# Sandwich layer on one core: the attention's input normalised by ScalarE a tile ahead, an own order for the first tile, the last tile closed in halves

## The chip, the cores and the metric

The kernel runs on one core of one Trainium2 chip. The metric is device time in microseconds (us) for one execution. The core has five engines with a queue of instructions each: TensorE (PE, products and transposes), VectorE (DVE), ScalarE (ACT), GpSimd (POOL) and SyncE (SP, which here only starts transfers). They wait for one another by semaphores.

## What is computed

Two residual blocks on 8 sequences of 1024 tokens of width 128, in float32. Attention has no softmax: scores are multiplied by a decay of 0.96875 per token of distance, causal.

```python
def _L0_attn_ref(x, Wq, bq, Wk, bk, Wv):
    q = jnp.einsum('bsh,oh->bso', x, Wq) + bq
    k = jnp.einsum('bsh,oh->bso', x, Wk) + bk
    v = jnp.einsum('bsh,oh->bso', x, Wv)
    D = decay_mask(seq_len, GAMMA, x.dtype)
    scores = jnp.einsum('bqh,bkh->bqk', q, k) * D[None]
    return jnp.einsum('bqk,bkh->bqh', scores, v)
def _L0_ffn_ref(x, w1_w, w1_s, w2_w, w2_s, h1_w, h1_s, h2_w, h2_s, w3_w, w3_s):
    h = jax.nn.silu(_tlin(x, w1_w, w1_s)) * _tlin(x, w2_w, w2_s)
    h = jax.nn.gelu(_tlin(h, h1_w, h1_s), approximate=False)
    h = jax.nn.gelu(_tlin(h, h2_w, h2_s), approximate=False)
    return _tlin(h, w3_w, w3_s)
x = x + _layernorm(_L0_attn_ref(_layernorm(x), ...))
x = x + _layernorm(_L0_ffn_ref(_layernorm(x), ...))
```

`_tlin(x, w, s)` is `x @ w.T * s`; the hidden width is 512.

## The kernel before

A tile is 512 tokens: four chunks of 128. There are 16 tiles, two per sequence, written `(q, 0)` and `(q, 1)`; `t0` and `t1` are the first two. The second tile of a sequence takes over the first one's attention state, a sum of outer products that `state_chain` carries from chunk to chunk. `K = 4` is the hidden width in blocks of 128.

Every engine has its own hand-written order in one function per stage of the program: a prologue, `body` for the tiles 0 to 13 (the first two unrolled, the others in a hardware loop of two tiles a turn), `without_attention` for tile 14, `last_body` for tile 15, and a close. `body(tile)` interleaves four tiles: the two hidden layers of `tile`, the gated layer of the next (`ahead1`), the attention of the one after that (`ahead2`), and the last product, the norm and the residual of the one before (`behind`).

The steps of one tile, with the engine and the line where they record: DVE `x_stats` takes mean and variance of the input (L531, L538, L543); POOL `inverse_root` raises to the power -1/2 (L288); DVE `xs_normed` writes the normalised input `xs` in four pieces (L559); PE `xs_transposed` (L779), ACT `xsT_copied`; PE `queries` (L790), ACT `y_copied`; PE `outer_products` (L797), DVE `state_chain` (L570); PE `score_blocks` (L805), DVE `scores_masked` (L576); PE `retained` (L816, L818), ACT `r_copied` (L377); PE `values` (L826); DVE `attn_stats`, POOL root, DVE `residual1` (L590) gives `x1`; DVE `x1_stats`, POOL root, DVE `x2_normed` (L603); PE `x2_transposed` (L779), ACT `x2T_rounded` and DVE `x2T_low` split it into a high and a low part. Every product of the feed-forward part (L848) runs twice, with the high and with the low part of its input. `gated_layer` m = 0 to 3 feeds ACT `tanh_half`, DVE `silu_gate` and `silu_times`, ACT `silu_rounded`, DVE `ha_low` (L546). `hidden_layer(tile, m, layer)` feeds ACT `gelu` (L418, L420, computed twice: the full value and its rounded part), and POOL `gelu_low` for m = 0 to 2 (L294) or DVE for m = 3 subtracts to get the low part. `last_layer` is the product with w3, ACT `ffn_scaled` its scale (L387), PE `ffn_transposed`; DVE `ffn_stats`, POOL root, DVE `ffn_bias`, ACT `ffn_normed` (L393), POOL `residual2` (L302) and a store.

PE's order in `body` around the change is: hidden part 0 of layer 1, `last_layer(behind)`, hidden parts 1 and 2, `ffn_transposed(behind)`, `x2_transposed(ahead1)`, `xs_transposed(ahead2)`, hidden part 3, `queries`, `outer_products`, gated parts 0 and 1, and so on. There are two PSUM banks for hidden parts (`ps_h`), so part m waits until ACT has done part m - 2. ACT's order in `last_body` has `ffn_normed` of tile 14 between the first and the second `gelu` of the second hidden layer.

SP loads the inputs into two buffers, copies `x1` into one buffer `x1_late` for the second residual (`keep_x1`; it waits for POOL's `residual2` of the tile before), and stores the results. Its queue is in order.

Before the feed-forward part PE branches on a flag: if any weight has low bits, the products run in full float32, otherwise with rounded weights. ACT sums the low bits (`low_summed`), PE adds them over the partitions, DVE reduces them to one value (L739), and PE reads it and branches. `keep_warm` issues products whose result isn't used.

## Time and profile before

| | |
|---|---|
| median of 3 runs | 503.25 us (502.07 to 506.42) |
| the profiled execution | 502.17 us, of which the span of its instructions is 500.1 us |
| PE busy | 454.4 us (91% of the span), 2286 products |
| DVE busy | 386.5 us (77%), 1122 instructions |
| ACT busy | 311.3 us (62%), 536 |
| POOL busy | 218.0 us (44%), 188 |
| mean granted PE clock | 0.975 of 2.4 GHz |

Busy shares are averages over a prologue of about 60 us, 14 turns of the loop of about 28 us and a close of about 25 us, which have different limits. A PE that is busy counts products whose ends are modelled; what follows what is better read from their starts. The chain of work that ended last is put down to PE for 40% of the span, to issue for 22%, to DVE for 20% and to POOL for 11%.

### The profile page before, as it was taken

The page shows a single profiled execution, that of the slowest core. Times are in us where ns is not written, and L with a number is a line of the kernel's source. Part 1 is how long each engine was busy: PE and PEld are TensorE (multiplying, and loading weights), DVE is VectorE, ACT ScalarE, POOL GpSimd, SP SyncE. Part 2 cuts the span into 40 slices and gives each one's busy share as a digit, 9 for nine tenths or more (in the row PEclk, how much of TensorE's full clock was granted, in tenths as well). Part 3 has the DMA queues.
Part 4 walks back from the last instruction along what each step waited for, and adds up shares of the span by engine and source line. Part 5 has one row for each costly group of instructions (what it writes and reads, how often), then busy time and mean ns, then how long its engine had stood idle before and what let it go on. Part 6 is the DMA issues. An engine that isn't in the chain of part 4 may idle for free.

```text
span 500.1 us, 7918 instructions
## 1 busy us (share of the span) xinstructions
PE 454.4 (91%) x2286; PEld 366.7 (73%) x2286; DVE 386.5 (77%) x1122; ACT 311.3 (62%) x536; POOL 218.0 (44%) x188
## 2 busy tenths in 40 slices
PE   6837899999999999999999999999999999999873
PEld 5734687877778787877778687877778687877651
DVE  5438689797878789797878889788878889787423
ACT  4404566767667566767667576767657576767751
POOL 2310426264444536254444526354454626344442
PEclk9868899999999999999999999999999999999998
DMA  8010000200102010200202010100202020100001
GB/s 302 5 45 1 21 2 1 64 1 5 60 1 64 0 63 0 63 0 0 63 0 63 0 63 0 56 7 0 63 0 63 0 63 0 42 0 31 13 0 63
DMA packets 20241, 16.09 MB, mean 32 GB/s; under 512 B 1024, under 2 KB 17664, under 8 KB 19968
## 3 DMA queue, kind: packets, MB, share of 16 engines
q1 hardware_dynamic: 19936, 15.67, 9.7%
q10 hardware_dynamic: 288, 0.21, 0.2%
q8 instruction: 9, 0.15, 0.1%
q14 instruction: 8, 0.07, 0.0%
HBM read 7.48 MB, written 4.19 MB: 23 GB/s over the span
## 4 chain that ended last, share of the span: by engine, by line
PE 40%; issue 22%; DVE 20%; POOL 11%; ACT 5%; DMA 1%; POOLq 1%; DVEq 0%; ACTq 0%
PE ps_h L848 17%; PE ps_z L848 9%; POOL rstd L288 8%; DVE xs L559 7%; DVE stats L531 3%; PE ps_att L805 2%; PE ps_z L790 2%; ACT ha_hi L406 2%; PE ps_att L797 2%; POOL hc_lo L294 2%; DVE ha_lo L546 2%; PE ps_z L779 2%; DVE gate L614 2%; DVE h_a L620 2%; PE ps_att L816 1%
## 5 line engine op out<-in xcount | busy, mean ns | idle before, releaser
L418 ACT ACTIVATE h_g<-ps_h,scales 128x512 f32<-128x512 f32 x128 | 88.0, 688 | 73.7 <-PE ps_h L848 73.5
L288 POOL TENSOR_TENSOR rstd<-var_eps,neg_half 128x4 f32<-128x4 f32 x64 | 70.2, 1097 | 101.2 <-DVE var_eps L543 99.7
L848 PE MATMUL ps_h<-hb_hi,w_hi 128*128 128x512 f32 x256 | 102.6, 401 | 5.0 <-ACT hc_hi L420 5.0
L848 PE MATMUL ps_h<-ha_lo,w_hi 128*128 128x512 f32 x256 | 103.8, 405 | 1.7 <-DVE ha_lo L546 1.7
L848 PE MATMUL ps_h<-ha_hi,w_hi 128*128 128x512 f32 x256 | 103.2, 403 | 0.0
L848 PE MATMUL ps_h<-hb_lo,w_hi 128*128 128x512 f32 x256 | 100.0, 391 | 0.0
L294 POOL TENSOR_TENSOR hc_lo<-h_g,hc_hi 128x512 fp32r<-128x512 f32 x48 | 61.7, 1287 | 81.9 <-ACT hc_hi L420 81.9
L546 DVE TENSOR_TENSOR ha_lo<-h_a,ha_hi 128x512 fp32r<-128x512 f32 x64 | 62.6, 978 | 18.0 <-ACT ha_hi L406 18.0
L294 POOL TENSOR_TENSOR hb_lo<-h_g,hb_hi 128x512 fp32r<-128x512 f32 x48 | 61.7, 1297 | 11.3 <-ACT hb_hi L420 11.3
L848 PEld LDWEIGHTS ps_h<-ha_lo,w_hi 128*128 128x128 f32 x256 | 48.9, 191 | 17.9 <-DVE ha_lo L546 8.6
L848 PEld LDWEIGHTS ps_h<-hb_hi,w_hi 128*128 128x128 f32 x256 | 48.2, 188 | 14.9 <-ACT hc_hi L420 5.8
L406 ACT ACTIVATE ha_hi<-h_a 128x512 fp32r<-128x512 f32 x64 | 40.6, 635 | 25.9 <-DVE h_a L620 25.9
L848 PEld LDWEIGHTS ps_h<-ha_hi,w_hi 128*128 128x128 f32 x256 | 49.1, 192 | 10.3
L400 ACT ACTIVATE tanh_z<-ps_z,half_s 128x512 f32<-128x512 f32 x64 | 44.1, 689 | 19.8 <-PE ps_z L848 19.8
L848 PE MATMUL ps_z<-x2T_hi,w_hi 128*128 128x512 f32 x128 | 53.8, 420 | 2.6 <-DVE h_a L620 1.6
L848 PEld LDWEIGHTS ps_h<-hb_lo,w_hi 128*128 128x128 f32 x256 | 48.2, 188 | 9.2
L302 POOL TENSOR_TENSOR result<-ffn_n,x_late 128x512 f32<-128x512 f32 x15 | 19.4, 1291 | 79.7 <-ACT ffn_n L393 79.7
L848 PE MATMUL ps_z<-x2T_lo,w_hi 128*128 128x512 f32 x128 | 50.4, 393 | 0.0
L620 DVE SCALAR_TENSOR_TENSOR h_a<-gate,silu_s,ps_z 128x512 f32<-128x512 f32 x64 | 47.9, 748 | 2.3
L559 DVE TENSOR_SCALAR xs<-x_in,mean_var,rstd 128x127 f32<-128x127 f32 x64 | 46.3, 782 | 2.4 <-POOL rstd L288 0.6
L614 DVE SCALAR_TENSOR_TENSOR gate<-tanh_z,ps_z 128x512 f32<-128x512 f32 x64 | 43.4, 678 | 3.8 <-ACT tanh_z L400 3.7
L420 ACT ACTIVATE hc_hi<-ps_h,scales 128x512 fp32r<-128x512 f32 x64 | 43.7, 682 | 0.0
(103 smaller groups left out, 737.2 us busy)
## 6 DMA issues: line engine op xcount, KB each, us to landing
x_in<-in_x SPq DMA_DIRECT2D x16, 256.0 KB, 3.1
x_late<-x SPq DMA_DIRECT2D x16, 256.0 KB, 2.6
out<-result SPq DMA_DIRECT2D x15, 256.0 KB, 2.3
w_raw<-in_ffn_w SPq DMA_DIRECT2D x2, 1024.0 KB, 8.7
w_raw<-in_ffn_w SPq DMA_DIRECT2D x1, 512.0 KB, 5.7
w_raw<-in_ffn_w SPq DMA_DIRECT2D x1, 256.0 KB, 9.9
out<-result SPq DMA_DIRECT2D x2, 128.0 KB, 1.9
table<-in_table ACTq DMA_DIRECT2D x1, 193.5 KB, 2.9
```

The costliest lines, as they stand in the source:

```text
L288: nc.gpsimd.tensor_tensor(rstd[:, i, :], var_eps[:, i, :], neg_half[:], ALU.pow).then_inc(ln_rstd[i], 1)
L294: nc.gpsimd.tensor_tensor(lo[:, m, :], h_g[m][:], hi[:, m, :].bitcast(F32), ALU.subtract).then_inc(lo_done, 1)
L302: nc.gpsimd.tensor_tensor(result[b][:], ffn_n[:], x1_late[:], ALU.add).then_inc(result_done, 1)
L400: nc.scalar.activation(tanh_z[m % 2][:], z_bank(m, 0)[:], ACT.Tanh, scale=half_s1[:, m:m + 1]).then_inc(tanh_done, 1)
L406: nc.scalar.activation(ha_hi[:, m, :], h_a[m % 2][:], ACT.Copy).then_inc(ha_hi_done, 1)
L418: nc.scalar.activation(h_g[m][:], ps_h[m % 2][:], ACT.Gelu, scale=s_m).then_inc(done, 1)
L420: nc.scalar.activation(out[:, m, :], ps_h[m % 2][:], ACT.Gelu, scale=s_m).then_inc(hi_done, 1)
L546: nc.vector.tensor_tensor(out, full, hi.bitcast(F32), sub).then_inc(done, 1)
L559: last = nc.vector.tensor_scalar(xs[b][:, c, 0:P - 1], x_in[b][:, c, 0:P - 1], mean_var[:, 0, c, 0:1], rstd[:, 0, c:c + 1], sub, mult)
L614: nc.vector.scalar_tensor_tensor(gate[m % 2][:], tanh_z[m % 2][:], 1.0, z_bank(m, 0)[:], add, mult).then_inc(gate_done, 1)
L620: nc.vector.scalar_tensor_tensor(h_a[m % 2][:], gate[m % 2][:], silu_s[:, m:m + 1], z_bank(m, 1)[:], mult, mult).then_inc(silu_done, 1)
L848: return nc.tensor.matmul(out, w, half if exact else half.bitcast(F32), start=start, stop=stop)
```

## The change

The statistics of an attention input are taken in the `body` of a tile sooner (`ahead3` instead of `ahead2`), and so is POOL's root. A new DVE function, `xs_scaled_mean`, forms minus the mean times the root, and ACT's new `xs_normed` writes `xs` as scale times input plus bias, behind the first `gelu` of the next `body`. The loads move up in SP's queue, the stores back. The first tile gets a `first_body` on each engine: parts of t1's attention move from before the first hidden layer into it or behind the gated layer, the flag is formed and branched on sooner, the third gated part goes to the hidden layer's banks, and POOL takes over low parts. The loop covers the pairs 1 to 5, and pair 6 is unrolled. In the last tile the fourth part of the second hidden layer, the w3 product and everything behind run in two halves of 256 tokens, with `LAST_H`, `LAST_W` and `LAST_T` naming a bank per half; the norm of tile 14 there moves from ACT to DVE, behind the last `lo` part, POOL's root and `residual2` of tile 14 move behind the first two low parts, and DVE's result is one operation (`ffn_n` times root plus `x1_late`) instead of two.

The order of the tiles (`steps`, on every engine), and SP's queue in the loop:

```diff
-            body((0, 0))
+            first_body((0, 0))
             body((0, 1))
...
             with sp.Fori(1, TILES // 2 - 2) as q:
+                load((q + 1, 1))
                 keep_x1((q, 0))
-                load((q + 1, 1))
+                store((q - 1, 1))
+                load((q + 2, 0))
+                keep_x1((q, 1))
                 store((q, 0))
-                keep_x1((q, 1))
-                load((q + 2, 0))
-                store((q, 1))
```

POOL: `inverse_root`, `body`, the prologue (it now also forms three of the first tile's four `ha_lo`), and the last tile:

```diff
+                if i == 0:
+                    wait(pool, xs_done, count(before(tile)))
...
                 inverse_root(ahead1, 2)
-                inverse_root(ahead2, 0)
                 gelu_low(tile, 0, 1)
+                if not is_number(tile, TILES - 3):
+                    inverse_root(after(ahead2), 0)
                 gelu_low(tile, 1, 1)
...
+            inverse_root((1, 0), 0)
+            for m in range(K - 1):
+                pool.wait_ge(ha_hi_done, m + 1)
+                nc.gpsimd.tensor_tensor(ha_lo[:, m, :], h_a[m % 2][:], ha_hi[:, m, :].bitcast(F32), ALU.subtract).then_inc(ha_lo_done, 1)
...
+            for h in range(2):
+                part = slice(2 * h, 2 * h + 2)
+                pool.wait_ge(last_stats, 4 * h + 3)
+                nc.gpsimd.tensor_tensor(rstd[:, 3, part], var_eps[:, 3, part], neg_half[:, part], ALU.pow).then_inc(last_rstd, 1)
```

ACT: the new function, its place in `body`, the last hidden part, the prologue:

```diff
+            def xs_normed(tile):
+                q, b = tile
+                wait(act, xs_bias, count(tile) - 2)
+                wait(act, r_ps, count((q - 1, b)))
+                for c in range(CHUNKS):
+                    last = nc.scalar.activation(xs[b][:, c, 0:P - 1], x_in[b][:, c, 0:P - 1], ACT.Identity,
+                                                bias=neg_mr[:, 0, c:c + 1], scale=rstd[:, 0, c:c + 1])
+                last.then_inc(xs_done, 1)
...
                 gelu(tile, 0, 1)
+                xs_normed(ahead2)
+                ffn_scaled(behind)
...
+                act.wait_ge(w3_ps, TILES - 1)
+                wait(act, *low_done(1, tile, K - 1))
+                for h in range(2):
+                    act.wait_ge(h2_ps, count(tile, K) + h)
+                    nc.scalar.activation(h_g[K - 1][:, half(h)], LAST_H[h][:, half(h)], ACT.Gelu, scale=s_m).then_inc(gelu2_done, 1)
+                    nc.scalar.activation(hc_hi[:, K - 1, half(h)], LAST_H[h][:, half(h)], ACT.Gelu, scale=s_m).then_inc(hc_hi_done, 1)
...
             x2T_rounded(t0)
+            xs_normed((1, 0))
             tanh_half(t0, 0)
```

DVE: the new function, the first half of its `first_body`, `body`, a piece of the last tile's close, the prologue:

```diff
+            def xs_scaled_mean(tile):
+                wait(dve, ln_rstd[0], count(tile))
+                nc.vector.scalar_tensor_tensor(neg_mr[:, 0, :], mean_var[:, 0, :, 0], -1.0, rstd[:, 0, :], mult, mult).then_inc(xs_bias, 1)
...
+            def first_body(tile):
+                ahead1, ahead2 = after(tile), after(after(tile))
+                attn_stats(ahead1)
+                residual1(ahead1)
+                x1_stats(ahead1)
+                x2_normed(ahead1)
+                state_chain(ahead2)
+                x2T_low(ahead1)
+                scores_masked(ahead2)
...
                 x1_stats(ahead1)
-                if finish:
-                    gelu_low(behind, K - 1, 2)
-                x_stats(ahead2)
+                gelu_low(behind, K - 1, 2)
+                if ahead3 is not None:
+                    x_stats(ahead3)
                 x2_normed(ahead1)
-                xs_normed(ahead2)
...
+                ffn_stats(behind)
                 x2T_low(ahead1)
+                if ahead3 is not None:
+                    xs_scaled_mean(ahead3)
                 state_chain(ahead2)
...
+                dve.wait_ge(result_done, TILES - 1)
+                for c in chunks:
+                    last = nc.vector.tensor_scalar(ffn_n[:, c, :], LAST_T[h][:, chunk(c)], mean_var[:, 3, c, 0:1], None, sub)
+                last.then_inc(last_stats, 1)
...
             state_chain(t0)
+            scores_masked(t0)
             xs_normed(t1)
-            scores_masked(t0)
             attn_stats(t0)
+            dve.wait_ge(flag_ps, 1)
+            nc.vector.reduce_sum(flag[0:1, :], ps_att[0][0:1, 0:len(PIECES)], axis=mybir.AxisListType.X).then_inc(flag_done, 1)
             state_chain(t1)
             residual1(t0)
             x1_stats(t0)
...
             x2_normed(t0)
+            x_stats((1, 0))
             x2T_low(t0)
-            attn_stats(t1)
+            xs_scaled_mean((1, 0))
```

PE: the first half of its `first_body`, what stands behind the branch, what stands before it, the last hidden part in halves:

```diff
+                def first_body(tile):
+                    ahead1, ahead2 = after(tile), after(after(tile))
+                    hidden_layer(tile, 0, 1)
+                    hidden_layer(tile, 1, 1)
+                    hidden_layer(tile, 2, 1)
+                    xs_transposed(ahead2)
+                    hidden_layer(tile, 3, 1)
+                    queries(ahead2)
+                    outer_products(ahead2)
+                    x2_transposed(ahead1)
+                    score_blocks(ahead2)
+                    gated_layer(ahead1, 0)
...
+                keep_warm(ps_z[0][0], 4)
+                x2_transposed(t0)
+                keep_warm(ps_z[0][0], 4)
+                gated_layer(t0, 0, queries_in_bank=False)
+                gated_layer(t0, 1)
+                gated_layer(t0, 2)
                 retained(t1)
-                x2_transposed(t0)
+                gated_layer(t0, 3)
                 values(t1)
...
+            retained(t0)
             xs_transposed(t1)
-            retained(t0)
-            keep_warm(ps_z[0][0], 2)
+            values(t0)
             queries(t1)
-            values(t0)
+            pe.wait_ge(low_sums_done, len(PIECES))
+            nc.tensor.matmul(ps_att[0][0:1, 0:len(PIECES)], ones[:], low_sums[:], start=True, stop=True).then_inc(flag_ps, 1)
             outer_products(t1)
             score_blocks(t1)
...
+                    for h in range(2):
+                        for k in range(K):
+                            part(LAST_H[h][:, half(h)], W_H2 + k * hidden + (K - 1) * P, hb_hi[:, k, half(h)], k == 0, False)
+                            last = part(LAST_H[h][:, half(h)], W_H2 + k * hidden + (K - 1) * P, hb_lo[:, k, half(h)], False, k == K - 1)
+                        last.then_inc(h2_ps, 1)
```

## Rows read from the trace of the kernel before

**Rows 1.** Busy by stretch: length, PE, PEld, DVE, ACT, POOL, clock, DMA, GB/s

```profile
44.00:48.00 4.00, 3.92 (x9) 2.32 (x9) 3.90 (x7) 2.30 (x4) 0.00 (x0) 0.57 0.01 4
255.36:283.65 28.29, 27.38 (x141) 22.11 (x141) 23.95 (x69) 18.95 (x33) 13.37 (x12) 1.00 0.09 28
```

**Rows 2.** Waits, whole run: who <- for whom: us, times, longest

```profile
PE ps_z L779 <- DVE xs L559: 11.6, 14, 1.3
```

**Rows 3.** Timeline, PE, loop: start, us, operation, idle before it

```profile
423.07 0.60 PE L779 MATMUL ps_att<-table,ffnT 128*128 128x128 f32 x4
423.50 0.60 PE L779 MATMUL ps_z<-table,x 128*128 128x128 f32 x4
424.88 0.66 PE L779 MATMUL ps_z<-table,xs 128*128 128x128 f32 x4 [0.78 <-DVE xs L559]
```

**Rows 4.** Timeline, DVE, POOL and ACT, the same turn

```profile
414.65 1.12 DVE L590 SCALAR_TENSOR_TENSOR x<-ps_att,rstd,x_in 128x128 f32<-128x128 f32 x4
418.90 0.86 DVE L531 BATCH_NORM_STATS2 stats<-x_in 128x6 f32<-128x128 f32 x4
420.53 1.11 DVE L603 TENSOR_SCALAR x<-x,mean_var,rstd 128x128 f32<-128x128 f32 x4
421.77 3.06 DVE L559 TENSOR_SCALAR xs<-x_in,mean_var,rstd 128x127 f32<-128x127 f32 x4
...
418.46 1.38 POOL L288 TENSOR_TENSOR rstd<-var_eps,neg_half 128x4 f32<-128x4 f32 x1 [2.27 <-DVE var_eps L543]
421.71 2.52 POOL L294 TENSOR_TENSOR hb_lo<-h_g,hb_hi 128x512 fp32r<-128x512 f32 x2
...
419.58 0.69 ACT L387 ACTIVATE ffnT<-ps_z,scales 128x512 f32<-128x512 f32 x1 [0.97 <-PE ps_z L848]
421.44 0.69 ACT L418 ACTIVATE h_g<-ps_h,scales 128x512 f32<-128x512 f32 x1 [1.17 <-PE ps_h L848]
431.49 1.50 ACT L393 ACTIVATE ffn_n<-ps_att,neg_mr,rstd 128x128 f32<-128x128 f32 x4
```

**Rows 5.** Timeline, the start, DVE and PE

```profile
13.29 2.47 DVE L559 TENSOR_SCALAR xs<-x_in,mean_var,rstd 128x127 f32<-128x127 f32 x4
22.47 0.89 DVE L531 BATCH_NORM_STATS2 stats<-ps_att 128x6 f32<-128x128 f32 x4 [6.11 <-PE ps_att L826]
28.55 0.14 DVE L739 TENSOR_REDUCE flag<-ps_att 1x1 f32<-1x4 f32 x1
29.78 1.11 DVE L603 TENSOR_SCALAR x<-x,mean_var,rstd 128x128 f32<-128x128 f32 x4 [0.49 <-POOL rstd L288]
...
33.02 0.77 PE L816 MATMUL ps_h<-scores,xs 128*128 128x128 f32 x2 [7.81 <-issue]
36.56 1.06 PE L779 MATMUL ps_z<-table,x 128*128 128x128 f32 x4
39.13 0.47 PE L848 MATMUL ps_z<-x2T_hi,w_hi 128*128 128x512 f32 x1 [0.36 <-DVE x2T_lo L546]
76.22 0.39 PE L848 MATMUL ps_h<-ha_hi,w_hi 128*128 128x512 f32 x1
```

**Rows 6.** Timeline, the end, PE, POOL and DVE

```profile
486.58 0.50 PE L848 MATMUL ps_h<-hb_hi,w_hi 128*128 128x512 f32 x1 [3.21 <-ACT hc_hi L420]
494.56 1.02 POOL L288 TENSOR_TENSOR rstd<-var_eps,neg_half 128x4 f32<-128x4 f32 x1 [5.36 <-DVE var_eps L543]
496.90 0.75 DVE L773 TENSOR_TENSOR result<-ffn_n,x_late 128x256 f32<-128x256 f32 x2
```

**Rows 7.** Timeline, DVE, the stage without attention

```profile
448.18 2.08 DVE L603 TENSOR_SCALAR x<-x,mean_var,rstd 128x128 f32<-128x128 f32 x4 [0.90 <-POOL rstd L288]
```

**Rows 8.** Transfers: the loads (line 236), the page's copies

```profile
DMA to landing us min/median/max: 2.5/3.1/4.1
x_late<-x SPq DMA_DIRECT2D x16, 256.0 KB, 2.6
```

**Rows 9.** Chain that ended last: eight products of 512 columns

```profile
256.01 1.83 PE ps_h L848 x8
```

More of the change, by code:

```diff
@@ L221, in chunk, with half @@
             return slice(c * P, (c + 1) * P)
[L223 to L224 removed]
+        def half(h):
+            return slice(h * 2 * P, (h + 1) * 2 * P)
         def parts_of(i):
@@ L435, in body @@
                 tanh_half(ahead1, 1)
-                if finish:
-                    ffn_normed(behind)
+                ffn_normed(behind)
                 silu_rounded(ahead1, 0)
@@ L521, in _ @@
             silu_rounded(t0, 3)
-            steps(body, without_attention, last_body, act.Fori)
-            ffn_scaled(LAST)
+            steps(first_body, body, without_attention, last_body, act.Fori)
+            for h in range(2):
+                act.wait_ge(w3_ps, TILES + h)
+                nc.scalar.activation(ffnT[:, half(h)], LAST_W[h][:, half(h)], ACT.Identity, scale=scales[:, S_3:S_3 + 1]).then_inc(ffnT_done, 1)
         @block.vector
@@ new lines, in first_body @@
+            def first_body(tile):
+                ahead1, ahead2 = after(tile), after(after(tile))
+                attn_stats(ahead1)
[5 more added lines that the diff above has]
+                scores_masked(ahead2)
+                gelu_low(tile, K - 1, 1)
+                silu_gate(ahead1, 0)
+                silu_times(ahead1, 0)
+                x_stats(after(ahead2))
+                silu_gate(ahead1, 1)
+                silu_times(ahead1, 1)
+                ha_low(ahead1, 0)
+                xs_scaled_mean(after(ahead2))
+                ha_low(ahead1, 1)
+                silu_gate(ahead1, 2)
+                silu_times(ahead1, 2)
+                ha_low(ahead1, 2)
+                attn_stats(ahead2)
+                silu_gate(ahead1, 3)
+                silu_times(ahead1, 3)
+                residual1(ahead2)
+                ha_low(ahead1, 3)
@@ L699, in last_body @@
                 ffn_stats(behind)
-                ffn_bias(behind)
-                gelu_low(tile, K - 1, 2)
+                dve.wait_ge(hc_lo_done, count(tile, K - 1, K - 2))
+                dve.wait_ge(hc_hi_done, count(tile, K, K - 1))
+                lo_part(hc_lo[:, K - 2, :], h_g[K - 2][:], hc_hi[:, K - 2, :], hc_lo_done)
+                for h in range(2):
+                    dve.wait_ge(hc_hi_done, count(tile, K) + h)
+                    lo_part(hc_lo[:, K - 1, half(h)], h_g[K - 1][:, half(h)], hc_hi[:, K - 1, half(h)], hc_lo_last)
+                dve.wait_ge(ln_rstd[3], count(behind))
+                dve.wait_ge(result_done, count(before(behind)))
+                for c in range(CHUNKS):
+                    last = nc.vector.tensor_scalar(ffn_n[:, c, :], ps_ffn[:, chunk(c)], mean_var[:, 3, c, 0:1],
+                                                   rstd[:, 3, c:c + 1], sub, mult)
+                last.then_inc(ffn_n_done, 1)
             nc.vector.memset(neg_half[:], -0.5).then_inc(consts_done, 1)
@@ L853, in gated_layer @@
                         wait(pe, x2T_lo_done, count(tile))
-                    wait(pe, silu_done, count(tile, K, m - 1))
+                    if m != 2 or not is_number(tile, 0):
+                        wait(pe, silu_done, count(tile, K, m - 1))
                     for i, column in enumerate((W_1, W_2)):
@@ new lines, in last_body @@
+                    pe.wait_ge(ffnT_done, count(before(tile)))
+                    for k in range(K - 1):
+                        pe.wait_ge(hc_hi_done, count(tile, K, k + 1))
+                        wait(pe, *low_done(2, tile, k))
+                        for h in range(2):
+                            part(LAST_W[h][:, half(h)], W_3 + k * P, hc_hi[:, k, half(h)], k == 0, False)
+                            last = part(LAST_W[h][:, half(h)], W_3 + k * P, hc_lo[:, k, half(h)], False, False)
@@ new lines, in last_body @@
+                    for h in range(2):
+                        k = K - 1
+                        pe.wait_ge(hc_hi_done, count(tile, K) + h)
+                        pe.wait_ge(hc_lo_last, count(tile) + h)
+                        part(LAST_W[h][:, half(h)], W_3 + k * P, hc_hi[:, k, half(h)], False, False)
+                        last = part(LAST_W[h][:, half(h)], W_3 + k * P, hc_lo[:, k, half(h)], False, True)
+                        last.then_inc(w3_ps, 1)
+                    for h in range(2):
+                        pe.wait_ge(ffnT_done, count(tile) + h)
+                        for c in (2 * h, 2 * h + 1):
+                            last = nc.tensor.transpose(LAST_T[h][:, chunk(c)], ffnT[:, chunk(c)], table[:, C_IDENT:C_IDENT + P])
+                        last.then_inc(ffn_ps, 1)
```

198 lines of the change are left out of this document (110 added, 88 removed).

## The prediction

> **What bounds the kernel now.** I read the busy time by stretch first. One turn of the steady loop, from the transposes of one attention input to those of the next, lasts 28.29 us, and TensorE (PE) is busy for 27.38 of them at a granted clock of 1.00, the upper of its two levels (2.4 GHz); VectorE (DVE) is busy for 23.95, ScalarE (ACT) for 18.95, GpSimd (POOL) for 13.37 [rows 1]. So PE sets the pace, and only its pauses and the stretches at a low clock can be won. The waits over the whole run name the pause that comes once a turn: `xs_transposed` waits for DVE's `xs`, 14 times, 11.6 us in all [rows 2]. The timeline of one turn shows its inside. PE issues the transposes of `ffnT` at 423.07 and of `x2` at 423.50, 0.43 later; those of `xs` could have followed at 423.93 and start at 424.88, with 0.78 us printed as idle [rows 3]. DVE begins `xs` at 421.77, after `x_stats` (418.90) and `x2_normed` (420.53), and needs 3.06 us for four pieces, beside POOL's two subtractions from 421.71 on; `x2_normed`, four pieces of nearly the same shape without POOL beside it, takes 1.11 [rows 4]. What is late is thus a DVE operation on the order of one tile, slowed by POOL.
>
> The first and the last tile have other limits. At the start DVE forms the flag at 28.55 + 0.14, and PE's first product behind the branch on it comes at 33.02, so the branch takes 4.33 us; the first gated layer starts at 39.13 and the second tile's hidden layer at 76.22 [rows 5]. Between 44 and 48 us PE's mean granted clock is 0.57, near the lower level (1.2 GHz), after pauses of PE; from 51 to 55 there is a second such stretch [rows 1]. At the end PE stands for 3.21 us at 486.58, because ACT does the `gelu` that frees the bank only after `ffn_normed` of the tile before; then statistics, root, normalisation and sum follow for the whole tile, one behind the other, until 497.65, and the span ends 2.45 later [rows 6].
>
> **The change, loop.** There are 13 turns of `body` after the first tile, 1 to 13. In each the change removes DVE's four `xs` pieces (3.06) and the wait behind them. Gain per turn: between 0.78, the idle time printed, and 0.95 (424.88 less 423.93); I take 0.9, as start times, not modelled ends, count for what follows. 13 x 0.9 = 11.7 us, at most 12.4. It is kept only if nothing else is late at 423.93:
> - ACT's four pieces. The row nearest in shape is `ffn_normed`, 1.50 us for four [rows 4]. In ACT's order they stand behind `gelu(tile, 0, 1)` and before `ffn_scaled`. There ACT idles for 0.97 before `ffnT` (419.58) and 1.17 before the next `gelu` (421.44) [rows 4]: 2.14 us for 1.50. `ffn_scaled` moves by 1.50 - 0.97 = 0.53, ends at 420.8 and has until 423.07. `gelu(tile, 1, 1)` doesn't move. Cost nothing; without that cover 1.50 per turn. `xs_bias` is ready a turn ahead, so ACT doesn't stand on it.
>  The Trainium skill (ScalarE: Activation LUTs, Rules for kernel authors) wants additions and multiplications on VectorE rather than ScalarE. By that rule the move costs 1.50 - 1.11 = 0.39 us a tile, 5 us in 13 turns, instead of gaining 11.7; the rows here don't bear it out while POOL is at work (3.06 against 1.50). What it would do here is rival 3.
> - DVE's new `xs_scaled_mean` on 128x4, as `ffn_bias`, stands in the room that `xs` leaves. Cost nothing, with 3.06 us of cover.
> - `x2_normed` becomes the last thing DVE owes before the transposes. POOL's first subtraction now follows the root directly: 418.46 + 1.38 = 419.84, and 1.26 (half of 2.52) more is 421.10 [rows 4]. A DVE piece that meets it stands until it ends: in the stage without attention `x2_normed` beside one such subtraction took 2.08 instead of 1.11 [rows 7]. So `x2_normed` ends at 421.1 + 0.3 for a variance held with it (estimate) + 1.11 = 422.5 at worst, and PE wants it at 423.50: slack 1.0.
> - The load of `x_in` is now needed a tile sooner. It can go out when `residual1` has freed the buffer, 414.65 + 1.12 = 415.77; landing takes 3.1 us in the median (2.5 to 4.1) [rows 4, 8], so 418.9, and `x_stats` starts at 418.90. No wait in the median, 1.0 at the maximum, which the slack takes. SP's new order puts each load ahead of the copy and the store that wait for POOL's result, so nothing that waits stands before it; the stores come later by a place, and nothing waits for them before the end.
> - POOL's added wait on `xs_done` (due at 420.1 by ACT's place, asked for at 421.1): nothing; behind it stand the second and third subtraction, whose inputs come later. The unrolled turns are the same instructions: nothing.
> If the slack is eaten in part, half of the term is left: 6.
>
> **Start.** `scores_masked(t0)` now goes before `xs_normed(t1)`, which took 2.47 us from 13.29 on, beside POOL's weight rounding [rows 5]. So `scores_masked` runs from 13.3 to 14.0 (estimate: 0.7 for 512 columns, as ACT's `gelu` of [rows 4]), and `retained(t0)`, which waited for it behind those 2.47 us, runs before `xs(t1)` is there: 14.0 + 2.47 = 16.5. The transposes of `xs(t1)` add 0.66 [rows 3], `values(t0)` 0.9 (half of the 1.83 that eight products of twice its work take [rows 9]): 18.0. Before, DVE began `attn_stats(t0)` behind `values(t0)` at 22.47 and ended `x2_normed(t0)` at 29.78 + 1.11 = 30.89 [rows 5]. These 8.4 us still follow: 26.5. The flag is now formed inside them, behind statistics of 1.63 (420.53 - 418.90 [rows 4]), and PE reaches it when queries, outer products and scores of t1 are through, some 2.5 us after 18.0: at 20.5. The branch ends at 20.5 + 4.33 = 24.8, under DVE's chain, where before it stood alone. From the transposes of `x2` to the first gated layer it was 39.13 - 36.56 = 2.57 [rows 5], so now 29.1; `x_stats((1,0))`, 1.63, fits beside it. Gain 10.0.
>
> From there to the second tile's hidden layer it was 76.22 - 39.13 = 37.1 us. PE's work in that stretch is about 28.3: a turn less its pause, 28.29 - 0.95, less w3 products and transposes of a tile behind, 1.83 + 0.43, plus 16 products of gated layer, 3.66 [rows 1, 3, 9], less 0.4 of small pauses. The other 8.8 were pauses and low clock. The new order moves `retained(t1)` and `values(t1)` into the stretch, 2.7 us. Its pauses, estimated from durations: 1.0 before the fourth gated layer (two gates and two products of 0.7 each behind ACT's four `xs` pieces), 1.1 for POOL's and DVE's last `ha_lo`, 0.6 for `state_chain`: 2.7. Low clock: between none and two stretches like that from 44 to 48, each 4 x (1 - 0.57) = 1.7; I take 2.5, since the branch still makes a pause of 4 us. 28.3 + 2.7 + 2.7 + 2.5 = 36.2: gain 0.9. The start together 11 us; from 8 (low clock ahead of the branch too, second part worse) to 13.
>
> **End.** PE's last hidden part starts at 486.58 - 3.21 = 483.4 instead of 486.58, as ACT has no `ffn_normed` there and the halves go to banks that are free [rows 6]. A `gelu` on half the columns costs between 0.37 (a quarter of 1.50) and 0.69 [rows 4]; I take 0.45, so ACT, done with the third at 484.6, ends its four at 486.4, DVE the last `lo` at 486.8, PE w3 at 487.1 and, after two halves of `ffnT`, the transposes at 488.3. Into this come three things that were done earlier: DVE normalises tile 14 (1.12, as four pieces from PSUM at 414.65 [rows 4], to 487.9); POOL adds it up (1.26, to 489.2), ahead of its roots; and SP's copy of `x1` waits for that sum, 2.6 to land [rows 8], 491.8. `residual2` is queued before the first root, and DVE's subtraction of the first half waits for its end. The second half's statistics follow, and its root (1.02 [rows 6]) ends near 492.2; the last sum near 493.3, instead of 496.90 + 0.75 = 497.65. Gain 4, from 2 (halves at the full price) to 5.
>
> **The sum.** 11 + 11.7 + 4 = 26.7. The profiled execution took 502.17 (span 500.1 and 2.07 around it): 475.5. The median shown is 1.08 above it: 476.5. The bounds give 503.25 - 30.4 = 472.9 and 503.25 - 16 = 487.2.
>
> **Rivals.**
> 1. The wait moves to `x2`. POOL's earlier subtraction holds DVE, `x2_normed` ends after 423.5, and PE waits there. For it: 2.08 in [rows 7]. Against: 1.0 of slack. With half of the gain left, 503.25 - 11 - 6 - 4 = 482; with none, 488. The Trainium skill (GPSIMD Engine Reference, Key points) states that POOL shares its SBUF interfaces with VectorE for instructions with two SBUF inputs or in a two-port mode; by that alone the collision is sure, and [rows 7] agree. Chance 0.13.
> 2. The start gives 4 instead of 11: the branch's pause lowers the clock for all that follows, and ACT, which does `xs((1,0))` before the first `tanh`, holds up the gates. For it: 0.57 in [rows 1]. Against: the flag's 8 us come off whatever the clock. 503.25 - 4 - 11.7 - 4 = 483.5. Chance 0.12.
> 3. ACT becomes late. If a piece from SBUF costs it more than 2.14 / 4 = 0.53, the next `gelu`, all of ACT behind it and PE's hidden part 3 move by the excess; at 0.77 (a quarter of DVE's 3.06) by 0.9 a turn, as much as was won: 503.25 - 15 = 488. Against: 1.50 for four in [rows 4]. The rule of the Trainium skill named above points this way. Chance 0.03.
> 4. Slower: `x_in` lands late. `x_stats` stands in DVE's order before `x2_normed`, and `x2_normed` and all of the gated layer queue behind it. Beyond the slack of 1.0 each microsecond costs 13. It turns the sign from 1.0 + 26.7 / 13 = 3.1 us beyond the median, a landing of 6.2; at 8, 13 x (8 - 4.1) = 51, so 503.25 - 26.7 + 51 = 527. Against: the longest landing of 16 is 4.1 [rows 8]. Chance 0.05; and 0.04 that a landing near 6 leaves it within 1%, at about 500.
>
> **How the numbers follow.** Forecast 476.5 with 0.63. Faster by over 1%, about what a measurement of this kernel can tell from no change: 0.63 + 0.13 + 0.12 + 0.03 = 0.91; within 1% 0.04; slower 0.05. The range from 471 to 486 holds the forecast's bounds with the spread of the runs, and rivals 1 and 2 at their likelier prices.
>
> **What would show it.** Loop: PE's wait for `xs` gone, a turn of 27.4, no new PE wait for `x2` or DVE wait for `x_in`. Start: the first product behind the branch near 25, the first gated layer near 29, the second tile's hidden layer near 65. End: no pause of 3 us before the last hidden part, and the last sum some 10 us after that part starts, where it was 11.1 and 3.2 of waiting. A turn that stays at 28, a gated layer after 33, or a wait of `x_stats` for a DMA would make it wrong.

## The result: 473.76 us, 0.941 of before

The changed kernel takes 473.76 us in the median (473.00 to 473.98), the kernel before in the same comparison 503.14 (502.07 to 506.42): ratio 0.941, 95% interval 0.938 to 0.945. Predicted were 476.5 us, with a range from 471 to 486. The profiled execution took 473.64, its span 471.8.

Busy time of the changed kernel over the span, then by stretch (length, PE, PEld, DVE, ACT, POOL, clock, DMA, GB/s):

```profile
PE 448.1 (95%) x2306; PEld 365.9 (78%) x2306; DVE 359.9 (76%) x1085; ACT 330.2 (70%) x591; POOL 220.9 (47%) x191
```

```profile
28.00:32.00 4.00, 4.00 (x14) 3.32 (x13) 0.97 (x3) 2.68 (x6) 1.01 (x1) 0.50 0.00 0
44.00:48.00 4.00, 4.00 (x23) 3.15 (x21) 2.70 (x11) 3.24 (x6) 3.48 (x3) 1.00 0.22 66
264.76:292.01 27.25, 27.13 (x142) 22.24 (x141) 21.96 (x66) 20.45 (x38) 13.50 (x12) 1.00 0.09 29
```

The turn is 27.25 us where [rows 1] had 28.29 (in the mean of 13 turns 27.27 and 28.25). PE does the same work in it, with 0.12 us without work instead of 0.91. From 36 to 72 us the granted clock is at its upper level; the stretch at 0.57 of [rows 1] is gone, and a low clock stands earlier instead (0.50 from 28 to 32).

PE's waits over the whole run, the longest sums (who <- for whom: us, times, longest):

```profile
PE ps_h L949 <- DMA table<-in_table: 4.0, 1, 4.0
PE ps_z L949 <- issue: 3.4, 1, 3.4
PE ps_z L892 <- DVE x L667: 1.8, 2, 1.1
PE ps_h L961 <- ACT hc_hi L455: 1.7, 1, 1.7
```

The wait for `xs` of [rows 2] is gone, and none of PE's waits in this list comes more than twice. One turn, PE, ACT, DVE and POOL (start, us, operation, idle before it):

```profile
291.58 0.60 PE L892 MATMUL ps_att<-table,ffnT 128*128 128x128 f32 x4
292.01 0.60 PE L892 MATMUL ps_z<-table,x 128*128 128x128 f32 x4
292.45 0.60 PE L892 MATMUL ps_z<-table,xs 128*128 128x128 f32 x4
...
287.00 1.64 ACT L395 ACTIVATE xs<-x_in,neg_mr,rstd 128x127 f32<-128x127 f32 x4
...
287.42 0.87 DVE L595 BATCH_NORM_STATS2 stats<-x_in 128x6 f32<-128x128 f32 x4
288.85 0.80 DVE L607 TENSOR_SCALAR var_eps<-mean_var,eps_col,table 128x4 f32<-128x4 f32 x1
289.56 1.11 DVE L667 TENSOR_SCALAR x<-x,mean_var,rstd 128x128 f32<-128x128 f32 x4
...
288.33 1.29 POOL L303 TENSOR_TENSOR hb_lo<-h_g,hb_hi 128x512 fp32r<-128x512 f32 x1
```

The three transposes follow one another by 0.43 and 0.44 us; in [rows 3] the third came 1.38 behind the second. POOL's first subtraction now lies over DVE's variance (0.80 us instead of about 0.29), and `x2_normed` ends at 290.67, 1.3 ahead of its transposes.

**Where the 28.5 us of the profiled executions came from.** Landmarks are the transposes of `x2` in each turn, in the two profiles.

| stretch | before | after | gain | predicted |
|---|---|---|---|---|
| to the third tile's transposes | 84.51 | 74.00 | 10.51 | 11 |
| 13 turns behind them | 367.29 | 354.47 | 12.82 | 11.7 |
| from there to the span's end | 48.30 | 43.33 | 4.97 | 4 |
| around the span | 2.07 | 1.84 | 0.23 | 0 |

The start, as PE and DVE show it in the changed kernel:

```profile
20.12 0.14 DVE L841 TENSOR_REDUCE flag<-ps_att 1x1 f32<-1x4 f32 x1
24.26 1.16 PE L949 MATMUL ps_z<-table 128*128 128x128 f32 x8 [3.42 <-issue]
26.53 1.12 PE L892 MATMUL ps_z<-table,x 128*128 128x128 f32 x4 [1.11 <-DVE x L667]
29.21 0.77 PE L961 MATMUL ps_z<-x2T_hi,w_hi 128*128 128x512 f32 x1
64.83 0.40 PE L961 MATMUL ps_h<-ha_hi,w_hi 128*128 128x512 f32 x1
67.35 0.50 PE L961 MATMUL ps_h<-ha_lo,w_hi 128*128 128x512 f32 x1 [0.47 <-DVE ha_lo L610]
```

The branch still takes 4.0 us (20.26 to 24.26), but DVE's chain to `x2` runs beside it. The first gated layer starts at 29.21 (39.13 in [rows 5]) and the second tile's hidden layer at 64.83 (76.22). The gain of 11.39 there shrinks to 10.51 at 74.00: the product with the fourth `ha_lo` starts 0.89 later behind the hidden layer's first product than in the kernel before (2.52 us instead of 1.63), 0.47 of it printed as a wait.

The end, PE, POOL, DVE and SP:

```profile
459.86 0.28 PE L961 MATMUL ps_h<-hb_hi,w_hi 128*128 128x256 f32 x1
465.99 0.71 POOL L386 TENSOR_TENSOR rstd<-var_eps,neg_half 128x2 f32<-128x2 f32 x1
467.74 0.70 POOL L386 TENSOR_TENSOR rstd<-var_eps,neg_half 128x2 f32<-128x2 f32 x1 [1.04 <-DVE var_eps L872]
465.96 0.47 SPq L253 DMA_DIRECT2D x_late<-x  x1
468.37 1.14 DVE L884 SCALAR_TENSOR_TENSOR result<-ffn_n,rstd,x_late 128x128 f32<-128x128 f32 x4 [0.21 <-DMA x_late<-x]
```

No 3.21 us stand ahead of the last hidden part, and from its start to the end of the last sum it is 9.65 us (469.51 less 459.86) where [rows 6] give 11.07. The second half's root (to 468.44) and the copy of `x1` come at nearly the same moment.

### The profile page after: what moved, and what is told of

Its sections match the earlier page's. It is cut to its first block, busy times and chain, and to the rows that moved or that the text cites. A ratio compares the mean times of both kernels' runs of the same rounds, so it can differ in the third digit from the quotient of the medians.

```text
span 471.8 us, 7937 instructions
## 1 busy us (share of the span) xinstructions
PE 448.1 (95%) x2306; PEld 365.9 (78%) x2306; DVE 359.9 (76%) x1085; ACT 330.2 (70%) x591; POOL 220.9 (47%) x191
## 4 chain that ended last, share of the span: by engine, by line
PE 46%; DVE 30%; issue 13%; ACT 6%; POOL 2%; DMA 1%; DVEq 1%; ACTq 0%; POOLq 0%; SPq 0%
PE ps_h L961 24%; PE ps_z L961 9%; DVE stats L595 6%; DVE gate L678 5%; DVE h_a L684 4%; ACT ha_hi L441 4%; DVE ha_lo L610 4%; DVE x L654 3%; DVE mean_var L602 3%; PE ps_att L918 3%; PE ps_z L892 3%; PE ps_z L903 2%; PE ps_att L910 2%; DVE hc_lo L610 2%; PE ps_att L892 2%
## 5 line engine op out<-in xcount | busy, mean ns | idle before, releaser
L961 PE MATMUL ps_h<-hb_hi,w_hi 128*128 128x512 f32 (+1 forms) x256 | 101.9, 398 | 1.7 <-ACT hc_hi L455 1.7
L961 PE MATMUL ps_h<-ha_lo,w_hi 128*128 128x512 f32 x256 | 102.1, 399 | 1.2 <-DVE ha_lo L610 0.8
L961 PE MATMUL ps_h<-ha_hi,w_hi 128*128 128x512 f32 x256 | 101.8, 398 | 0.0
L961 PE MATMUL ps_h<-hb_lo,w_hi 128*128 128x512 f32 (+1 forms) x256 | 99.4, 389 | 0.0
L297 POOL TENSOR_TENSOR rstd<-var_eps,neg_half 128x4 f32<-128x4 f32 x63 | 69.0, 1094 | 63.7 <-DVE var_eps L607 60.6
L303 POOL TENSOR_TENSOR hc_lo<-h_g,hc_hi 128x512 fp32r<-128x512 f32 x47 | 60.7, 1291 | 78.2 <-ACT hc_hi L455 78.2
L610 DVE TENSOR_TENSOR ha_lo<-h_a,ha_hi 128x512 fp32r<-128x512 f32 x61 | 60.6, 993 | 18.3 <-ACT ha_hi L441 18.3
L435 ACT ACTIVATE tanh_z<-ps_z,half_s 128x512 f32<-128x512 f32 x63 | 43.4, 690 | 18.5 <-PE ps_z L961 17.8
L961 PEld LDWEIGHTS ps_h<-ha_hi,w_hi 128*128 128x128 f32 x256 | 48.1, 188 | 10.3 <-ACT ha_hi L441 0.4
L595 DVE BATCH_NORM_STATS2 stats<-ps_att 128x6 f32<-128x128 f32 x124 | 27.5, 284 | 25.4 <-PE ps_att L892 23.8
L455 ACT ACTIVATE hb_hi<-ps_h,scales 128x512 fp32r<-128x512 f32 x64 | 43.6, 681 | 0.0
```

Of the source, the lines that this page charges most:

```text
L297: nc.gpsimd.tensor_tensor(rstd[:, i, :], var_eps[:, i, :], neg_half[:], ALU.pow).then_inc(ln_rstd[i], 1)
L303: nc.gpsimd.tensor_tensor(lo[:, m, :], h_g[m][:], hi[:, m, :].bitcast(F32), ALU.subtract).then_inc(lo_done, 1)
L435: nc.scalar.activation(tanh_z[m % 2][:], z_bank(tile, m, 0)[:], ACT.Tanh, scale=half_s1[:, m:m + 1]).then_inc(tanh_done, 1)
L455: nc.scalar.activation(out[:, m, :], ps_h[m % 2][:], ACT.Gelu, scale=s_m).then_inc(hi_done, 1)
L595: last = nc.vector.bn_stats(stats[:, i, c, :], source(c))
L610: nc.vector.tensor_tensor(out, full, hi.bitcast(F32), sub).then_inc(done, 1)
```

## The experiments

All are timed against the kernel before; the changed kernel's ratio, to compare with, is 0.941.

### Is it ScalarE, the lookahead, or POOL's subtractions?

The theory of the prediction has two halves: DVE's `xs` is slow because POOL works beside it, and it is cured by moving it to ScalarE with statistics a tile sooner. Four runs take these apart. The first adds one wait to the kernel before, in POOL's `body`:

```diff
                 inverse_root(ahead2, 0)
+                wait(pool, xs_done, count(ahead2))
                 gelu_low(tile, 0, 1)
```

> The kernel before, with one wait more: POOL's first subtraction of a turn waits until DVE's xs is done. Theory A (DVE's four xs pieces take 3.06 us only because POOL's two subtractions hold them): xs takes about 1.1 us, is there before PE asks, and PE's wait for xs goes: 14 turns by 0.83 (what the waits of before list) to 0.95 us, so about 490.5 us, a turn of 27.4. Theory B (the pieces are slow by themselves or the statistics come too late for a tile two ahead, so that ScalarE or the lookahead is needed): xs stays near 3 us or PE still waits for it, 500 to 504 us.

Measured: 487.69 us, ratio 0.970 (0.967 to 0.974). DVE and POOL in one turn, then PE:

```profile
297.47 1.11 DVE L604 TENSOR_SCALAR x<-x,mean_var,rstd 128x128 f32<-128x128 f32 x4
298.71 1.11 DVE L560 TENSOR_SCALAR xs<-x_in,mean_var,rstd 128x127 f32<-128x127 f32 x4
300.62 0.89 DVE L532 BATCH_NORM_STATS2 stats<-ps_att 128x6 f32<-128x128 f32 x4 [0.80 <-PE ps_att L780]
...
297.64 1.04 POOL L288 TENSOR_TENSOR rstd<-var_eps,neg_half 128x4 f32<-128x4 f32 x1 [0.86 <-DVE var_eps L544]
299.98 3.77 POOL L294 TENSOR_TENSOR hb_lo<-h_g,hb_hi 128x512 fp32r<-128x512 f32 x3 [1.30 <-DVE xs L560]
```

```profile
300.41 0.60 PE L780 MATMUL ps_z<-table,x 128*128 128x128 f32 x4
300.85 0.60 PE L780 MATMUL ps_z<-table,xs 128*128 128x128 f32 x4
```

The same four pieces take 1.11 us instead of 3.06 once POOL stands aside, PE doesn't wait for them, and the 13 turns take 354.18 us, as in the changed kernel (354.47). One line gives the loop's whole gain, without ScalarE and without the lookahead. It came out below what was expected, as a turn gains 1.0 and not 0.83 to 0.95, and the first tile's turn 1.46.

The second moves `xs` to ScalarE in the kernel before, with the statistics where they were:

```diff
                 x2_normed(ahead1)
-                xs_normed(ahead2)
+                xs_scaled_mean(ahead2)
...
                 gelu(tile, 1, 1)
+                xs_normed(ahead2)
                 gelu(tile, 2, 1)
```

> The kernel before, with xs on ScalarE (behind the second gelu of the turn) but with statistics of the same turn as before. If the engine alone is enough, 490 to 491 us. If the lookahead is needed as well: the root of x comes at 421.6 in the turn shown, ScalarE gets to xs at 422.7 and ends it at 424.3, where PE asks at 423.93: the wait falls from 0.95 to about 0.45 a turn, 14 turns by 0.45, so about 496 to 497 us, and PE's wait names ScalarE.

Measured: 501.61 us, 0.997 (0.994 to 0.999). DVE, POOL, ACT and PE:

```profile
310.04 2.52 POOL L294 TENSOR_TENSOR hb_lo<-h_g,hb_hi 128x512 fp32r<-128x512 f32 x2
310.10 1.25 DVE L649 SCALAR_TENSOR_TENSOR neg_mr<-mean_var,rstd 128x4 f32<-128x4 f32 x1
...
311.39 1.64 ACT L369 ACTIVATE xs<-x_in,neg_mr,rstd 128x127 f32<-128x127 f32 x4 [0.37 <-DVE neg_mr L649]
...
313.09 0.66 PE L793 MATMUL ps_z<-table,xs 128*128 128x128 f32 x4 [0.68 <-ACT xs L369]
```

Nearly nothing is won. The bias that ScalarE needs is a DVE operation on four columns, 0.15 us elsewhere, and here it takes 1.25, to the end of POOL's first subtraction. The engine alone is no cure: the collision moves to the bias. I had expected 496 to 497, as I had costed the bias at its free price.

The third takes the changed kernel and puts the loop's `xs` back on DVE, behind `x2_normed`; the statistics stay a tile ahead:

```diff
                 gelu(tile, 0, 1)
-                xs_normed(ahead2)
...
                 x2_normed(ahead1)
+                xs_normed(ahead2)
...
-                if ahead3 is not None:
-                    xs_scaled_mean(ahead3)
```

> The changed kernel, with xs of the loop back on DVE behind x2_normed, the statistics still taken a tile sooner (lookahead alone). If ScalarE is what wins, PE waits for xs again as before, 0.9 a turn in 13 turns: 473.8 + 11.7, about 485 us. If what wins is that POOL's first subtraction now comes before x2_normed ends (POOL 288.33 to 289.62, x2_normed to 290.67 in the turn shown), xs runs from 290.8; with POOL's second subtraction at 291.30 holding its last pieces it ends near 292.0 to 293.1, where PE asks at 292.45: between 474 and 482 us.

> The lookahead alone once more, xs of the loop on DVE, now with a second buffer for the mean so that each tile is normalised with its own; the work is the same as in the first such run. If POOL's subtraction, which now lies under x2_normed, was the cause, it stays at 473 us, and ScalarE is not what wins; if the first run was fast for its shared buffer, 480 us or more.

Measured: 472.97 us, 0.940 (0.938 to 0.943), and with the second buffer 473.03, 0.938 (0.935 to 0.941). In the first of the two the one buffer for the mean is overwritten before `xs` reads it, so that `xs` subtracts the next tile's mean; the instructions are the same in number and size. DVE and POOL in the second:

```profile
289.22 1.11 DVE L667 TENSOR_SCALAR x<-x,mean_var,rstd 128x128 f32<-128x128 f32 x4
290.25 1.10 DVE L623 TENSOR_SCALAR xs<-x_in,mean_var,rstd 128x127 f32<-128x127 f32 x4
...
288.00 1.29 POOL L303 TENSOR_TENSOR hb_lo<-h_g,hb_hi 128x512 fp32r<-128x512 f32 x1
291.43 1.01 POOL L297 TENSOR_TENSOR rstd<-var_eps,neg_half 128x4 f32<-128x4 f32 x1 [2.15 <-DVE xs L623]
292.41 2.53 POOL L303 TENSOR_TENSOR hb_lo<-h_g,hb_hi 128x512 fp32r<-128x512 f32 x2
```

DVE does all of it in time, and the kernel is as fast as the changed one. POOL's root now waits for `xs` (the wait that the change put into `inverse_root`), so its next subtraction comes behind `xs`, and the first one comes before. So what wins in the loop is POOL's order against DVE's; the move to ScalarE is worth nothing here, and costs nothing.

The fourth is the kernel before with the loop's part of the change alone (`xs` on ACT, `x_stats(ahead3)`, POOL's and SP's order); start and last tile are the old ones:

```diff
                 gelu(tile, 0, 1)
+                xs_normed(ahead2)
...
-                x_stats(ahead2)
+                if ahead3 is not None:
+                    x_stats(ahead3)
                 x2_normed(ahead1)
-                xs_normed(ahead2)
```

> The kernel before, with the loop's part of the change alone (xs on ScalarE, statistics a tile sooner, SP's order), old start and old last tile. If the parts add up, the 13 turns' 12.8 us and the first tile's turn's 0.8 come off: about 490 us. If start and end gain only together with the loop, or the loop hides part of them, the result is off that by more than 2 us. Rival 1 of the prediction would show as PE waiting for x2 in each turn (496 or more).

Measured: 486.83 us, 0.969 (0.965 to 0.972), and 354.51 us for the 13 turns: the loop's gain stands by itself. The total is 3 below the 490 expected. Of the profiles' difference 1.46 lie in the first tile's turn and 1.7 ahead of it, and 0.9 are given back at the end, where the granted clock falls (more on this with the order of the last tile). But the first landmark, 36.56 in the kernel before, lies between 36.07 and 38.57 in three kernels here whose start is unchanged, so that a microsecond or two in the start of a single profile prove little.

### How much slack has the load, and how much ScalarE?

```diff
                 wait(sp, x1_done, count((q - 1, b)))
+                if not isinstance(q, int) or q > 1:
+                    wait(sp, ln_stats[2], count((q - 1, b), 3, 1))
```

The second of these two runs waits for the variance, `count((q - 1, b), 3)`.

> The changed kernel, with each load of the loop also waiting for the statistics (not the variance) of x1: the load goes out some 1.7 us later. By the prediction's account there is about 1.4 us before PE's transposes of x2 are late (x2_normed ends 290.67, PE asks at 292.01) and 0.2 between the landing and x_stats: the first 1.5 us cost nothing, the rest 13 us per us: 473.8 plus 0 to 4, so 474 to 478 us. If the load has no slack and every microsecond counts 13 fold: about 495. If x_stats does not matter to the path at all: 473.8 here and in the next run.

> As the run with the statistics, but the load waits for x1's variance, another 0.7 to 0.8 us later, about 2.4 us later than in the changed kernel. Slack of 1.5 and a slope of 13: 0.9 us late in 13 turns, 473.8 + 12, about 485 us, with DVE waiting for x_in and PE for x2. No slack: about 505. No effect: 473.8.

Measured: 474.02 us, 0.941 (0.936 to 0.945), and 482.71, 0.959 (0.954 to 0.963). DVE in the first, then DVE and PE in the second:

```profile
289.37 0.88 DVE L597 BATCH_NORM_STATS2 stats<-x_in 128x6 f32<-128x128 f32 x4 [1.53 <-DMA x_in<-in_x]
```

```profile
295.68 0.87 DVE L597 BATCH_NORM_STATS2 stats<-x_in 128x6 f32<-128x128 f32 x4 [2.37 <-DMA x_in<-in_x]
298.48 0.66 PE L894 MATMUL ps_z<-table,x 128*128 128x128 f32 x4 [0.53 <-DVE x L669]
```

DVE waits 1.53 us a turn for the load and it costs nothing; 0.84 more costs 8.7 us, 0.72 in each of the 12 turns that hold such a load. Rival 4 is a real mechanism: if each microsecond beyond the slack costs one in every turn, as the prediction had it, the slack is 1.65 us (2.37 less 0.72) instead of 1.0. The first run agrees: `x2_normed` ends there 0.22 ahead of its transposes (292.12 against 292.34), so a little more than 1.53 is free.

```diff
+                if twice:
+                    for c in range(CHUNKS):
+                        nc.scalar.activation(xs_again[:, c, 0:P - 1], x_in[b][:, c, 0:P - 1], ACT.Identity,
+                                             bias=neg_mr[:, 0, c:c + 1], scale=rstd[:, 0, c:c + 1])
                 for c in range(CHUNKS):
...
-                xs_normed(ahead2)
+                xs_normed(ahead2, twice=True)
```

> The changed kernel, with ScalarE doing the four xs pieces of the loop twice (the first four into a buffer that nothing reads): 3.3 us where 1.64 were. Rival 3 as the prediction put it (beyond a cover of 2.14 us the next gelu and PE's hidden part 3 move by the excess): 1.1 us a turn, 13 turns, about 488 us. If there is more slack behind it (in the turn shown the gelu would start at 290.9 instead of 289.95 and end near 292.1, while PE's hidden part 3 starts at 292.81): no change, 474 us.

Measured: 473.79 us, 0.940 (0.937 to 0.943). ACT in one turn:

```profile
286.78 1.64 ACT L397 ACTIVATE xs_again<-x_in,neg_mr,rstd 128x127 f32<-128x127 f32 x4
288.31 1.64 ACT L400 ACTIVATE xs<-x_in,neg_mr,rstd 128x127 f32<-128x127 f32 x4
289.86 0.67 ACT L427 ACTIVATE ffnT<-ps_z,scales 128x512 f32<-128x512 f32 x1
290.43 0.67 ACT L458 ACTIVATE h_g<-ps_h,scales 128x512 f32<-128x512 f32 x1
```

Twice the work on ScalarE costs nothing. Rival 3's limit of 2.14 us of idle time was no limit: the `gelu` behind is late too, and PE needs its bank only after the three transposes.

### The start and the end

The flag alone, in the kernel before (both steps move up; the lines that fall away at their later places are left out here):

```diff
             values(t0)
+            pe.wait_ge(low_sums_done, len(PIECES))
+            nc.tensor.matmul(ps_att[0][0:1, 0:len(PIECES)], ones[:], low_sums[:], start=True, stop=True).then_inc(flag_ps, 1)
             outer_products(t1)
...
             attn_stats(t0)
+            dve.wait_ge(flag_ps, 1)
+            nc.vector.reduce_sum(flag[0:1, :], ps_att[0][0:1, 0:len(PIECES)], axis=mybir.AxisListType.X).then_inc(flag_done, 1)
```

> The kernel before, with only the flag earlier: PE's product for it before outer_products of the second tile, DVE's sum behind attn_stats of the first. By the prediction's step the branch (4.33 us) then ends near 28.5, under DVE's chain; retained(t1) can start when scores_masked(t1) is there, near 29.3 instead of 33.02: 3.7 us off, about 499.4 us. If what holds the first gated layer is DVE's chain to x2 (30.89) and the low clock behind the pause, not the branch, less than 1.5 us comes off: 501.6 or more.

Measured: 499.97 us, 0.992 (0.989 to 0.996). PE:

```profile
28.34 0.80 PE L816 MATMUL ps_h<-scores,xs 128*128 128x128 f32 x2 [4.09 <-DVE scores L576]
```

PE waits for `scores` there and no longer for the branch (33.02 with 7.81 of issue in [rows 5]). The gain, 3.8 us by the medians (2.2 to 5.8 by the interval), is the one expected: a bit over a third of the start's term. The other parts of the start weren't taken apart.

The order of the last tile alone, in the kernel before:

```diff
-                gelu(tile, 0, 2)
-                ffn_normed(before(tile))
-                for m in range(1, K):
+                for m in range(K):
                     gelu(tile, m, 2)
+                ffn_normed(before(tile))
...
                 gelu_low(tile, 0, 2)
-                residual2(before(tile))
                 gelu_low(tile, 1, 2)
                 gelu_low(tile, 2, 2)
+                residual2(before(tile))
```

> The kernel before, with only the order of the last tile's turn changed: ScalarE does ffn_normed of the tile before behind all gelus, POOL its sum behind the subtractions; no halves. If the pause of 3.21 us is the order's and nothing else becomes late, 3.0 us comes off: about 500.2 us, and the halves are worth the other 2 of the 4.97 us that the end gained. If the copy of x1, which now goes out later, or the sums behind it then end the kernel, less than 1.5 comes off: 501.7 or more.

Measured: 498.84 us, 0.989 (0.984 to 0.995): 4.9 us by the medians, an interval from 2.7 to 8. In the profile the stretch from the last transposes of `x2` to the end is 45.1 us (497.5 less 452.39) instead of 48.3: 3.2 for the order. What is left of 4.97, 1.8, is put down to the halves and the shorter close; no run has these alone.

The pause that the order removes can cost more than its 3.21 us. The four microseconds behind its end, in the kernel before and in the run with the early flag, whose last tile is the same (length, PE, PEld, DVE, ACT, POOL, clock, DMA, GB/s):

```profile
486.58:490.58 4.00, 3.96 (x15) 2.73 (x15) 0.56 (x1) 2.37 (x4) 2.62 (x3) 1.00 0.38 131
482.44:486.44 4.00, 4.00 (x9) 3.15 (x10) 0.00 (x0) 1.28 (x3) 2.61 (x3) 0.50 0.38 131
```

In the second, the pause of 3.22 us is followed by the lower clock level, nine products run where fifteen did, and the stretch to the end is 50.5 us instead of 48.3. Of the five profiles with the old end, two have 48.3 us and a clock of 1.00 here (the kernel before and POOL's wait), three have 49.2 to 50.5 and 0.50 to 0.64 (the loop alone, `xs` on ScalarE without the lookahead, the early flag). The seven with the whole new end have 43.3 to 43.4. So the end's 4.97 stands at the low side of what these profiles give, 4.9 to 7.1. What decides whether the clock falls, no run shows.

### A faster version

In the changed kernel PE still stands once a turn for DVE's last `hc_lo`, which DVE does behind the statistics of `x1`:

```profile
287.04 0.39 PE L961 MATMUL ps_z<-hc_hi,w_hi 128*128 128x512 f32 x1
287.55 0.50 PE L961 MATMUL ps_z<-hc_lo,w_hi 128*128 128x512 f32 x1
287.89 0.40 PE L961 MATMUL ps_h<-ha_hi,w_hi 128*128 128x512 f32 x1
```

```diff
-                x1_stats(ahead1)
                 gelu_low(behind, K - 1, 2)
+                x1_stats(ahead1)
```

> The changed kernel, with DVE's last hc_lo ahead of the statistics of x1 in each turn of the loop. PE stands for about 0.28 us a turn for that operand (286.99 to 287.55 less a product of 0.23, in the turn shown). If x2 has its 1.3 us of slack, x1's statistics may be 0.6 later and the pause goes: 14 turns by 0.28, so 473.8 - 3.9, about 470 us. If the later root and POOL's subtraction make x2 late, 473 to 478 us.

> As the run with the last hc_lo first, and in the last tile the sum reads x1 from its own buffer, without the copy of 2.4 us. In the changed kernel the first sum waits 0.21 us for that copy, and the second half's root ends at 468.44, so at most 0.2 to 0.4 us can be won: 0 to 0.4 us below the run with the last hc_lo first.

Measured: 467.43 us, 0.927 (0.924 to 0.930), and 467.31, 0.927 (0.924 to 0.930). The first gained 6.3 us where 3.9 were expected: the pause had been priced to the start of the waiting product alone. PE with the last `hc_lo` first:

```profile
283.47 0.39 PE L961 MATMUL ps_z<-hc_hi,w_hi 128*128 128x512 f32 x1
283.69 0.39 PE L961 MATMUL ps_z<-hc_lo,w_hi 128*128 128x512 f32 x1
283.92 0.39 PE L961 MATMUL ps_h<-ha_hi,w_hi 128*128 128x512 f32 x1
```

The 13 turns take 348.94 us instead of 354.47, a turn 26.84 in the mean instead of 27.27, and the kernel is 6.3 us faster than the changed one by the medians. The slack pays for it: `x2_normed` ends 0.64 ahead of its transposes (287.35 against 287.99), where it was 1.3. The direct `x1` in the last tile gives 0.12 by the medians, within the 0 to 0.4 expected and too little to tell from none.

## Why the prediction was right, and where it was not

The forecast (476.5) was 2.74 us too high. Worked out from the table above: the loop's term was 1.12 too small, the end's 0.97, the start's 0.49 too large, 0.23 lie around the span, and the median of the kernel before lay 1.08 above its profiled execution while the changed one's lies 0.12 above (0.96).

- **Loop, 0.9 a turn, at most 0.95.** The mechanism held, the size was off: 0.986, above the stated maximum. The step that failed is "start times, not modelled ends, count for what follows": I measured the pause up to the start of the waiting instruction only. From the transposes of `x2` to the product behind those of `xs` it is 1.80 us before (423.50 to 425.30) and 0.80 after (292.01 to 292.81). So 0.94 lie ahead of the start of the `xs` transposes, and 0.06 behind it, as they take 0.42 to the next start instead of 0.36. The last `hc_lo` shows it again: 0.29 ahead of it and 0.11 behind it (0.34 instead of 0.23), 0.40 of the 0.43 that a turn gained there in the mean.
- **"The change removes DVE's four pieces and the wait behind them."** True, but it isn't what was needed. The prediction saw POOL's two subtractions beside `xs` and priced only the move. By the runs the cause is POOL's order alone: one wait gives the same turn. The single pieces in the trace of the kernel before show how: the first two take 1.31 us each and end at 423.08 and 424.32, as POOL's two subtractions end at 423.00 and 424.23; the last two take 0.33. The Trainium skill (SBUF — State Buffer, SBUF: two separate sides) describes a port pair that is an exclusive lock: a GpSimd instruction, or a VectorE one in a 2-port mode or with two SBUF inputs, holds it for the whole instruction while the other blocks. The subtractions agree: an operation on four columns, with two SBUF inputs, took 1.25 us beside one, and 0.15 alone.
- **ScalarE's price.** Predicted 1.50 for four pieces, measured 1.64. The rule of the Trainium skill (ScalarE: Activation LUTs, Rules for kernel authors), additions and multiplications on VectorE, which the prediction set aside, holds for the operation itself: 1.11 on a DVE that POOL leaves alone against 1.64 on ScalarE. It decides nothing here, as both lie in slack.
- **`x2_normed` as the last thing owed, slack 1.0; POOL's subtraction ahead of it.** As predicted: the variance is held (0.80), `x2_normed` takes 1.11, slack 1.3. Rival 1 did not come.
- **Start.** The first gated layer at 29.1 was 29.21, the second tile's hidden layer near 65 was 64.83, the branch 4.0 for 4.33. The step that missed came behind them: I costed body 1 like any other turn, and it gave back 0.88 at `ha_lo`. That 10.51 came so near to 11 is in part luck: the stretch from the first gated layer to that hidden layer gained 1.47 (37.09 less 35.62) where the sum had 0.9, and the 0.88 was not in it. Nor is all of it the new order's: with POOL's one wait alone the first tile's turn is already 1.46 shorter (28.55 to 27.09). Rival 2 did not come: ScalarE's `xs((1,0))` ends at 31.08, ahead of the first `tanh` at 31.30, and the clock, 0.50 from 28 to 32, is at 0.98 in the next stretch and at 1.00 from 36 on.
- **End, 4, from 2 to 5.** 4.97, at the bound. The working itself gave 4.35 and I rounded down; of the rest, the root of two columns takes 0.71 where I had counted the 1.02 of four. The order is worth 3.2 of it in the profiles, as the pause of 3.21 said; the low clock that can follow this pause was not in the sum, and the profile of the kernel before doesn't have it.
- **Rival 4** did not come at the measured landings (2.8 us in the median); in the run with the delayed load it cost what it said, beyond a slack of 1.65 instead of 1.0. **Rival 3** rested on a cover that wasn't the limit.

## What to carry to other kernels

When an operation takes three times as long as its neighbour of the same shape, look at what another engine does in those microseconds before moving it: reordering the other engine may give the whole gain for one line. Price a pause to the start of the second instruction behind it, not of the first, and look in more than one profile at the clock that follows it. And idle time ahead of an instruction is not its slack: follow who reads its result, as the runs with a delayed load and a doubled operation did.
